# An output projection from f16 high and low parts, with three pieces of work moved in a software pipeline

## The chip, the cores and the metric

One core of one Trainium2 chip runs the whole kernel. The metric is the device time of one execution, in microseconds. In the text PE is TensorE (its weight loads are shown as PEld), DVE is VectorE, ACT is ScalarE, POOL is GpSimd and SP is SyncE, which issues the plain DMAs.

## What is computed

One transformer block on 16 batches of 256 tokens with 256 features, in float32:

```python
x = x + attention(layernorm(x))   # 16 heads of 16: q, k normalised per head, scores squared, causal mask, divided by their sum, then @ Wo.T
x = x + moe(layernorm(x))         # 64 experts, 6 chosen per token, at most 64 tokens an expert (per call), plus a shared expert
```

Attention: `q = norm(x @ Wq.T)`, `k = norm(x @ Wk.T)`, `v = x @ Wv.T`; `attn = (q k / 4)^2` under the causal mask; `o = attn @ v / (sum(attn) + 1e-5)`; the result is `o @ Wo.T`. The part that the change touches is that last product, the output projection.

## The kernel before

**Two phases.** The first goes through the 16 batches in a software pipeline, written out by hand for each engine. The second takes the experts two at a time, in 32 steps: gather the rows of the chosen tokens, two products, combine, scatter with addition to the output.

**The pipeline.** Each engine has a tuple ORDER of pairs (offset, stage). `run` (line 351) goes through it once per step n and calls each stage for batch n + offset: offset 2 is the first layernorm, 1 the projections of q, k and v, 0 scores, squares, masks and value products, -1 normalising, output projection, residual and second layernorm, -2 gate and shared expert, -3 positions and the table of tokens. `pipeline` (line 388) runs steps up to 3, then a hardware loop of two steps per turn for steps 4 to 11, then 12, 13 and a shorter `late` step 14. The rest of batches 12 to 15 is written out in `in_turn` lists. An engine works strictly in the order of its list: a stage that waits for a semaphore holds all that stands behind it on that engine. PE's list is at line 718, ACT's at 937, POOL's at 1078, DVE's at 1381.

**The stages that matter here**, with the lines of the kernel before:

- PE, in the second half of a step: `values` 1 (line 551, f32 products of squared scores with the weighted v), `scores` 2, `variances` (633), `output_projection` (643: four f32 matmuls of 128x256, two records each, line 648), `variance_transposes` (599, line 603), `scores` 3, `project_v` (623: twelve f16 matmuls through `split3`, lines 529 to 531), `values` 2, `shared_down` twice (670), `x2_transposes` (594, line 574 with `row`), `values` 3, `compact` (702). The next step begins with `x_transposes` (577, line 574 with `xn`), `scores` 0 and `count_before` (690, line 696).
- `split3(o, w, xx, first, last)` (line 527) multiplies two f16 pairs in three matmuls: high by high, low by high, high by low.
- ACT: `normalised_copy` (891) copies the transposed, normalised attention output from PSUM to `o_nt` in f32; `squares` (858) squares the scores; `out_copy` (866), `x2_high` (901) and `token_hots` (917, two products with the token numbers).
- POOL: `masks` (1051, the causal mask on the squares of two head pairs at a time, 0 to 7), `rsqrt1` and `rsqrt2` (1067). The list ends `(0, masks, 6), (-1, rsqrt2), (0, masks, 7)`. `values` 3 waits for masks 7, since it waits for `masked3`.
- DVE, in the middle of a step: `low` for k (1188), the softmax's sum, `one_hots` (1357), `weights`, `top8`, then `residual` (1239, waits for the output projection), `norms` (1195, waits for the variance transposes), `moments2`, `variance2`, `eps2` (1260), `keep6`, `invert_norms`, `weigh_v`, `normalise2` (1264), `add_shared` twice, `mark_chosen`, `choice`, `x2_low` (1272), `add_table`; the next step begins with `x_low`. `rsqrt2` waits for `eps2`, `normalise2` for `rsqrt2`, `x2_transposes` for `normalise2`.
- PSUM: the uses of a step take three banks in rotation (USES, line 310). `bank_free` makes PE wait until the use before on the same bank has been read: `count_before` so waits for `x2_low`, `project_v` for `variance_copy` (896), `shared_down` 1 for `norms`, `x_transposes` for `add_shared` 1.

At the start SP loads `wo_s` and four weights of the gate and the shared expert, all on the semaphore `s_in`; PE waits for the five before step 1, and POOL splits the shared down projection into f16 parts (`split_down`, 1044) after step 0.

In the expert phase POOL issues gathers (`gather`, 1110) and scatters (`scatter`, 1117). A gather waits for the one FLIGHT before it to have landed. The summed results go to a ring of 16 pieces `o_s` (line 278) cut out of tiles that are no longer used.

## Time and profile before

| | us |
|---|---|
| median of 3 runs | 487.81 (487.44 to 488.35) |
| the profiled execution's own time | 485.87 |
| its span, first to last instruction | 484.1 |
| what lies around the span | 1.77 |

| engine | busy us, share of the span |
|---|---|
| PE | 420.1 (87%) |
| PEld | 294.1 (61%) |
| DVE | 341.0 (70%) |
| ACT | 287.4 (59%) |
| POOL | 214.7 (44%) |

The times of the sum come from the one profiled execution. Busy PE counts the pipelined tails of matmuls, which overlap the next one: what a matmul costs the engine is read from the distance between the starts of two of them in the timeline. In the timeline a line that ends in a bracket was preceded by idle time of its engine, with what ended it.

### The profile page before, as it was taken

To read this page: it belongs to the slowest core of one execution; us is meant where nothing else is said; L and a number is where in the kernel's file an instruction comes from. 1 tells how busy PE (TensorE), PEld (TensorE's weight loads), DVE (VectorE), ACT (ScalarE), POOL (GpSimd) and SP (SyncE) were. 2 spreads that over 40 slices of the span, in tenths; PEclk is the share of its full clock that TensorE was granted. 3 is DMA by queue.
4 is the path that set the end of the run, shared out by engine and by line. 5 is a ranking of instruction groups with operands and counts; after the bars stand their busy time and mean duration, and the time that the engine had idled before them with its cause. 6 is when DMAs were issued, how large, how long until landed. Compare 5 with 4: busy or idle time off the path is not lost. (4 is left out here: it accounts for less than half of the span.)

```text
span 484.1 us, 13833 instructions
## 1 busy us (share of the span) xinstructions
PE 420.1 (87%) x4848; PEld 294.1 (61%) x4848; DVE 341.0 (70%) x1179; ACT 287.4 (59%) x712; POOL 214.7 (44%) x275
## 2 busy tenths in 40 slices
PE   0467789999999999999999999888776899999693
PEld 0244457767677676676776776656554476767462
DVE  3834556898887888888888888686886757575360
ACT  0335467678776786776867878676433464555241
POOL 3024333423343243433443334224616778788563
PEclk9969799999999999999999999999989999999797
DMA  6345063573551724516335274584614799963423
GB/s 172 121 142 172 26 202 114 161 237 101 163 163 62 222 86 136 173 67 205 110 112 173 94 257 143 158 249 157 217 57 150 235 307 247 290 138 54 73 20 34
DMA packets 76791, 72.58 MB, mean 150 GB/s; under 512 B 6873, under 2 KB 68297, under 8 KB 76745
## 3 DMA queue, kind: packets, MB, share of 16 engines
q1 hardware_dynamic: 70600, 64.25, 42.2%
q0 software_dynamic: 6144, 7.73, 8.8%
q8 instruction: 27, 0.44, 0.4%
q14 instruction: 20, 0.16, 0.1%
HBM read 47.29 MB, written 26.38 MB: 152 GB/s over the span
## 5 line engine op out<-in xcount | busy, mean ns | idle before, releaser
L1057 POOL TENSOR_SCALAR_AFFINE_SELECT a_sq<-a_sq 128x512 f32<-128x512 f32 x128 | 81.2, 644 | 179.0 <-ACT a_sq L863 178.2
L863 ACT ACTIVATE a_sq<-bank 128x384 f32<-128x384 f32 x256 | 107.4, 511 | 15.6 <-PE bank L547 15.2
L529 PE MATMUL bank<-x_hi,w_hi 128*128 128x256 f16 x128 | 37.9, 296 | 6.3 <-DVE x_lo L1186 2.8
L561 PE MATMUL bank<-a_sq,v_w 128*32 128x256 f32 x512 | 40.9, 391 | 0.8 <-POOL a_sq L1057 0.7
L530 PE MATMUL bank<-x_hi,w_lo 128*128 128x256 f16 x128 | 37.9, 296 | 0.0
L531 PE MATMUL bank<-x_lo,w_hi 128*128 128x256 f16 x128 | 37.8, 295 | 0.0
L648 PE MATMUL bank<-wo_s,o_nt 128*128 128x256 f32 x128 | 31.9, 392 | 0.0
L1504 DVE SCALAR_TENSOR_TENSOR k_hl<-q_sq,bank 128x96 f32<-128x96 f32 x32 | 8.1, 254 | 33.5 <-ACT q_sq L969 33.3
L546 PE MATMUL bank<-q_st,k_st 64*128 64x128 f16 x256 | 25.8, 222 | 6.3 <-DMA k_st<-k_stack_d 2.7
L547 PE MATMUL bank<-q_st,k_st 64*128 64x256 f16 x256 | 28.8, 271 | 0.0
L648 PEld LDWEIGHTS bank<-wo_s,o_nt 128*128 128x128 f32 x128 | 23.0, 190 | 8.5 <-issue 6.0
L1065 POOL TENSOR_TENSOR rs<-ve,mhalf 128x2 f32<-128x2 f32 x16 | 11.1, 695 | 38.5 <-DVE ve L1174 38.5
L904 ACT CAST x_hi<-bank 128x512 f16<-128x512 f32 x13 | 7.6, 585 | 34.0 <-PE bank L574 34.0
L1192 DVE SCALAR_TENSOR_TENSOR q_hl<-bank,b_c,q_hl 128x512 f16<-128x512 f32 x16 | 12.0, 751 | 20.9 <-ACT q_sq L889 20.9
L565 PE MATMUL bank<-a_sq,v_w 128*32 128x128 f32 x512 | 25.7, 273 | 0.0
L565 PEld LDWEIGHTS bank<-a_sq,v_w 128*32 128x32 f32 x512 | 16.7, 110 | 11.0
L870 ACT COPY o_t<-bank 128x512 f32<-128x512 f32 x32 | 18.9, 589 | 7.2 <-PE bank L565 7.2
L925 ACT ACTIVATE tok_hot<-lo_hot,token 128x512 f16<-128x512 f16 x30 | 20.6, 758 | 4.2 <-DVE lo_hot L1367 4.2
L586 PE MATMUL bank<-cst,o_t 128*128 128x128 f32 x128 | 20.8, 288 | 2.3 <-DVE x_lo L1186 2.3
L1180 DVE TENSOR_SCALAR xn<-x_all,mv,rs 128x256 f32<-128x256 f32 (+1 forms) x32 | 19.5, 650 | 4.6 <-POOL rs L1065 4.6
L546 PEld LDWEIGHTS bank<-q_st,k_st 64*128 64x128 f16 x256 | 11.2, 93 | 18.5 <-issue 15.4
L1243 DVE TENSOR_TENSOR x_all<-x_all,bank 128x512 f32<-128x512 f32 (+1 forms) x16 | 11.0, 687 | 16.2 <-PE bank L648 16.1
(296 smaller groups left out, 1364.3 us busy)
## 6 DMA issues: line engine op xcount, KB each, us to landing
k_stack_d<-k_hl SPq DMA_DIRECT2D x32, 256.0 KB, 2.5
q_st<-q_stack_d SPq DMA_DIRECT2D x32, 256.0 KB, 3.3
k_st<-k_stack_d SPq DMA_DIRECT2D x16, 512.0 KB, 4.8
w_gu<-in_wgu SPq DMA_DIRECT2D x16, 384.0 KB, 5.3
rows_d<-row SPq DMA_DIRECT2D x16, 320.0 KB, 2.8
x_all<-in_wgu SPq DMA_DIRECT2D x12, 384.0 KB, 5.2
x_all<-in_x SPq DMA_DIRECT2D x16, 256.0 KB, 4.8
q_stack_d<-q_hl SPq DMA_DIRECT2D x16, 256.0 KB, 2.1
```

The costliest lines, as they stand in the source:

```text
L529: pe.matmul(o, w[0], xx[0], start=first, stop=False)
L530: pe.matmul(o, w[1], xx[0], start=False, stop=False)
L531: return pe.matmul(o, w[0], xx[1], start=False, stop=last)
L546: pe.matmul(o[:, 0:128], kk[:, 128:256], qq[:, 128:256], start=True, stop=True, tile_position=(q, 0))
L547: mm = pe.matmul(o[:, 128:384], kk[:, 0:128], qq, start=True, stop=True, tile_position=(q, 0))
L561: pe.matmul(O_BANK[32 * j:32 * j + 32, c:c + 256], v_w[p][:, 0, h, :], a_sq[:, h % 8, 128:384], start=True, stop=False, tile_position=(0, ...
L565: mm = pe.matmul(O_BANK[32 * j:32 * j + 32, c + 128:c + 256], v_w[p][:, 1, h, :], a_sq[:, h % 8, 0:128], start=False, stop=True, tile_posi ...
L586: tr = pe.transpose(home(f"otr{t}", b)[:, 128 * g:128 * g + 128], o_t[:, g, 128 * t:128 * t + 128], ident)
L648: mm = pe.matmul(home("wo", b)[:, 256 * t:256 * t + 256], o_nt[:, c, 128 * t:128 * t + 128], wo_s[:, c, :], start=c == 0, stop=c == 1)
L863: sq = act.activation(a_sq[:, h % 8, :], S_BANK[h % 4][:, 0:384], ACT.Square)
L925: hot = act.activation(tok_of[:, t, :, :], low_of[:, t, :, :], ACT.Identity, scale=token_of(b)[:, t:t + 1])
L1057: m = pool.affine_select(out=a, in_=a, pattern=[[0, 2], [0, 2], [1, P]], compare_op=ALU.is_ge, fill=0.0, base=0, channel_multiplier=-1)
```

## The change

- The output projection: `wo_s` is split once, by POOL in the new `split_out`, into `wo_hi` and `wo_lo` in f16. ACT's `normalised_copy` writes `o_hi` in f16, a new DVE stage `normalised_low` writes `o_lo`, and PE multiplies with `split3`: twelve f16 matmuls for four f32 ones. `wo_s` now lies in the memory of `hi_hot`, which is written later.
- PE's order: `variance_transposes` stands behind `project_v`, `x2_transposes` behind `values` 3.
- ACT's order: `token_hots` stands behind `squares` 7 (before: ahead of `squares` 6), and `out_copy` 1 ahead of `x2_high`.
- DVE's order: `normalised_low` stands behind `low` of k; it is also put into the lists of the last batches.
- Before step 1 PE waits for `setup` 10 (the split of Wo) and no more for `s_in`; before step 2 for `setup` 12.
- FLIGHT goes from 7 to 6, and the ring `o_s` takes `o_hi` and `o_lo` for `o_nt`.

```diff
-FLIGHT = 7
+FLIGHT = 6
...
-        wo_s = sb("wo_s", [P, 2, H])
+        wo_hi = sb("wo_hi", [P, 2, H], F16)
+        wo_lo = sb("wo_lo", [P, 2, H], F16)
...
-        o_nt = sb("o_nt", [P, 2, T])
+        o_hi = sb("o_hi", [P, 2, T], F16)
+        o_lo = sb("o_lo", [P, 2, T], F16)
...
+        wo_s = hi_hot[:].rearrange("p t g e -> p (t g e)").bitcast(F32).rearrange("p (c m) -> p c m", c=2)
...
-        o_s = cut(o_t, *4 * [H]) + [piece for t in (o_n, o_nt, k_sq, *y) for piece in cut(t, H, H)]
-        o_s += [cut(t, H)[0] for t in (x_hi, x_lo)]
+        o_s = cut(o_t, *4 * [H]) + [piece for t in (o_n, k_sq, *y) for piece in cut(t, H, H)]
+        o_s += [cut(t, H)[0] for t in (o_hi, o_lo, x_hi, x_lo)]
...
                 for t in range(2):
                     for c in range(2):
-                        mm = pe.matmul(home("wo", b)[:, 256 * t:256 * t + 256], o_nt[:, c, 128 * t:128 * t + 128],
-                                       wo_s[:, c, :], start=c == 0, stop=c == 1)
+                        tok = slice(128 * t, 128 * t + 128)
+                        mm = split3(home("wo", b)[:, 256 * t:256 * t + 256], (o_hi[:, c, tok], o_lo[:, c, tok]),
+                                    (wo_hi[:, c, :], wo_lo[:, c, :]), c == 0, c == 1)
...
                      (-1, normalised_transposes), (0, values, 1), (0, scores, 2), (1, variances), (-1, output_projection),
-                     (1, variance_transposes), (0, scores, 3), (1, project_v), (0, values, 2), (-2, shared_down, 0),
-                     (-2, shared_down, 1), (-1, x2_transposes), (0, values, 3), (-3, compact))
+                     (0, scores, 3), (1, project_v), (1, variance_transposes), (0, values, 2), (-2, shared_down, 0),
+                     (-2, shared_down, 1), (0, values, 3), (-1, x2_transposes), (-3, compact))
...
-            pe.wait_ge(sem("s_in"), 16 * 5)
+            pe.wait_ge(sem("setup"), 10)
             body(Step(1, 1))
             pe.wait_ge(sem("s_ready"), 1)
-            pe.wait_ge(sem("setup"), 10)
+            pe.wait_ge(sem("setup"), 12)
...
-                act.copy(flat(o_nt[:]), home("ontr", b)[:]).then_inc(sem("ontr_read"), 1)
+                act.copy(flat(o_hi[:]), home("ontr", b)[:]).then_inc(sem("o_hi"), 1)
...
-                     (-1, normalised_copy), (0, squares, 4), (0, out_copy, 0), (0, squares, 5), (1, variance_copy), (-3, token_hots),
-                     (0, squares, 6), (0, squares, 7), (-1, x2_high), (0, out_copy, 1))
+                     (-1, normalised_copy), (0, squares, 4), (0, out_copy, 0), (0, squares, 5), (1, variance_copy),
+                     (0, squares, 6), (0, squares, 7), (-3, token_hots), (0, out_copy, 1), (-1, x2_high))
...
-                if k == 10:
+                if k == 8:
                     act.wait_ge(sem("y_out"), 16 * NB)
...
+            def split_out():
+
+                pool.wait_ge(sem("s_in"), 16 * 5)
+                pool.tensor_copy(flat3(wo_hi[:]), flat3(wo_s)).then_inc(sem("setup"), 1)
                 pool.wait_ge(sem("setup"), 9)
-                pool.tensor_tensor(flat3(wd_lo[:]), flat3(wsd_s[:]), flat3(wd_hi[:]), ALU.subtract).then_inc(sem("setup"), 1)
+                pool.tensor_tensor(flat3(wo_lo[:]), flat3(wo_s), flat3(wo_hi[:]), ALU.subtract).then_inc(sem("setup"), 1)
...
             for n in range(-2, 1):
                 body(Step(n, n % 2))
+            split_out()
             digit_tables()
             split_down()
...
+            def normalised_low(b, p):
+                dve.wait_ge(sem("o_hi"), b + 1)
+                dve.tensor_tensor(flat(o_lo[:]), home("ontr", b)[:], flat(o_hi[:]), ALU.subtract).then_inc(sem("ontr_read"), 1)
...
                      (1, low, "q", q_hl), (-3, add_before), (-2, negative_max), (-3, digits), (1, low, "k", k_hl),
-                     (-2, softmax_sum), (-3, short_digits), (-3, one_hots), (-2, weights), (-2, top8), (-1, residual),
+                     (-1, normalised_low), (-2, softmax_sum), (-3, short_digits), (-3, one_hots), (-2, weights), (-2, top8), (-1, residual),
                      (1, norms), (-1, moments2), (-1, variance2), (-1, eps2), (-2, keep6), (1, invert_norms), (1, weigh_v),
...
-                    (12, digits), (12, short_digits), (12, gated), (12, one_hots), (13, softmax_sum), (13, weights), (13, top8), (13, keep6),
+                    (12, digits), (12, short_digits), (14, normalised_low), (12, gated), (12, one_hots), (13, softmax_sum), (13, weights), (13, top8), (13, keep6),
...
-                    (13, digits), (13, short_digits), (13, hidden_shared), (13, one_hots), (15, residual), (15, moments2), (15, variance2),
+                    (13, digits), (15, normalised_low), (13, short_digits), (13, hidden_shared), (13, one_hots), (15, residual), (15, moments2), (15, variance2),
```

## Rows read from the trace of the kernel before

**Rows 1.** Busy time by engine, steps 3 to 13: window, length, busy time (instructions), PEclk
```profile
88.73:305.78 217.05, 215.15 (x2766) 152.18 (x2762) 181.01 (x616) 160.68 (x375) 80.07 (x121) 1.00 0.47 148
```

**Rows 2.** Timeline of PE, second half of step 8 and start of step 9
```profile
199.06 1.99 PE L648 MATMUL bank<-wo_s,o_nt 128*128 128x256 f32 x8
200.98 0.41 PE L603 MATMUL bank<-cst,var_t 128*128 128x128 f32 x2
201.32 0.23 PE L546 MATMUL bank<-q_st,k_st 64*128 64x128 f16 x2
...
201.76 0.28 PE L529 MATMUL bank<-w_hi,x_hi 128*128 128x256 f16 x1
...
203.17 0.64 PE L561 MATMUL bank<-a_sq,v_w 128*32 128x256 f32 x8
...
205.59 0.63 PE L574 MATMUL bank<-cst,row 128*128 128x128 f32 x4
206.15 0.64 PE L561 MATMUL bank<-a_sq,v_w 128*32 128x256 f32 x8
...
206.93 0.44 PE L712 MATMUL bank<-tok_hot,hi_hot 128*64 128x64 f16 x16
207.31 0.66 PE L574 MATMUL bank<-cst,xn 128*128 128x128 f32 x4
...
208.33 0.20 PE L696 MATMUL bank<-before,one_b 128*128 128x64 bf16 x1
```

**Rows 3.** Timeline of DVE, the same step
```profile
201.22 0.69 DVE L1243 TENSOR_TENSOR x_all<-x_all,bank 128x512 f32 x1 [0.81 <-PE bank L648]
201.82 0.28 DVE L1200 TENSOR_SCALAR qk_var<-bank 128x32 f32<-128x32 f32 x2
...
203.15 0.45 DVE L1262 TENSOR_SCALAR ve<-mv 128x2 f32<-128x2 f32 x1
...
204.71 0.73 DVE L1269 TENSOR_SCALAR row<-x_all,mv,rs 128x256 f32 x2
...
206.87 0.69 DVE L1274 TENSOR_TENSOR x_lo<-bank,x_hi 128x512 f16<-128x512 f32 x1
```

**Rows 4.** Timeline of PE, end of step 2: the last of the shared products, then `x2_transposes`
```profile
87.15 0.27 PE L530 MATMUL bank<-wd_hi,hs_lo 128*128 128x256 f16 x1
87.26 0.27 PE L531 MATMUL bank<-wd_lo,hs_hi 128*128 128x256 f16 x1
87.39 0.63 PE L574 MATMUL bank<-cst,row 128*128 128x128 f32 x4
```

**Rows 5.** Timeline of ACT, step 8: `normalised_copy` and `x2_high`
```profile
197.53 0.58 ACT L894 COPY o_nt<-bank 128x512 f32<-128x512 f32 x1
...
206.25 0.58 ACT L904 CAST x_hi<-bank 128x512 f16<-128x512 f32 x1 [2.68 <-PE bank L574]
```

**Rows 6.** Timelines of PE and DVE, step 0: `variance_transposes` and the `norms` that waited for it
```profile
42.61 0.41 PE L603 MATMUL bank<-cst,var_t 128*128 128x128 f32 x2 [1.03 <-ACT var_t L899]
...
43.05 0.29 DVE L1200 TENSOR_SCALAR qk_var<-bank 128x32 f32<-128x32 f32 x2 [2.17 <-PE bank L603]
```

**Rows 7.** Timeline of POOL, step 8: masks 6, `rsqrt2`, masks 7
```profile
202.94 0.64 POOL L1057 TENSOR_SCALAR_AFFINE_SELECT a_sq<-a_sq 128x512 f32<-128x512 f32 x1 [1.60 <-ACT a_sq L863]
203.68 0.69 POOL L1070 TENSOR_TENSOR rs<-ve,mhalf 128x2 f32<-128x2 f32 x1
204.33 0.64 POOL L1057 TENSOR_SCALAR_AFFINE_SELECT a_sq<-a_sq 128x512 f32<-128x512 f32 x1
```

**Rows 8.** Timelines at the start: PE's first scores of step 1, and POOL's `split_down`
```profile
48.50 0.24 PE L546 MATMUL bank<-q_st,k_st 64*128 64x128 f16 x2 [1.32 <-issue]
...
48.25 1.64 POOL L1049 TENSOR_TENSOR wd_lo<-wsd_s,wd_hi 128x768 f16<-128x768 f32 x1
```

**Rows 9.** Timeline of DVE, behind the pipeline: `residual` of batch 14
```profile
337.08 0.69 DVE L1243 TENSOR_TENSOR x_all<-x_all,bank 128x512 f32<-128x512 f32 x1 [1.17 <-PE bank L648]
```

**Rows 10.** Timeline of POOL, one gather; and all gathers (line 1114) up to landing
```profile
387.16 0.95 POOL L1114 DMA_INDIRECT row<-rows_d,slot_tok  x1 [0.30 <-issue]
...
DMA to landing us min/median/max: 2.9/5.1/6.9
```

More of the change, by code:

```diff
@@ L432, in _ @@
             sp.dma_start(x_all[:, 4:6, :], x_d[2]).then_inc(sem("x_in"), 16)
-            sp.dma_start(wo_s[:], wo.rearrange("(c p) m -> p c m", p=P)).then_inc(sem("s_in"), 16)
+            sp.dma_start(wo_s, wo.rearrange("(c p) m -> p c m", p=P)).then_inc(sem("s_in"), 16)
             for i, (w, m) in enumerate(((wsg, 192), (wsu, 192), (wg, 64))):
@@ L1047, in split_down @@
                 pool.tensor_copy(flat3(wd_hi[:]), flat3(wsd_s[:])).then_inc(sem("setup"), 1)
+                pool.wait_ge(sem("setup"), 11)
+                pool.tensor_tensor(flat3(wd_lo[:]), flat3(wsd_s[:]), flat3(wd_hi[:]), ALU.subtract).then_inc(sem("setup"), 1)
+            def split_out():
+                pool.wait_ge(sem("s_in"), 16 * 5)
+                pool.tensor_copy(flat3(wo_hi[:]), flat3(wo_s)).then_inc(sem("setup"), 1)
                 pool.wait_ge(sem("setup"), 9)
-                pool.tensor_tensor(flat3(wd_lo[:]), flat3(wsd_s[:]), flat3(wd_hi[:]), ALU.subtract).then_inc(sem("setup"), 1)
+                pool.tensor_tensor(flat3(wo_lo[:]), flat3(wo_s), flat3(wo_hi[:]), ALU.subtract).then_inc(sem("setup"), 1)
             def masks(b, p, pair):
@@ L1103, in _ @@
             pool.memset(later, 1.0).then_inc(sem("setup"), 1)
-            pool.wait_ge(sem("setup"), 11)
+            pool.wait_ge(sem("setup"), 13)
             pool.tensor_copy(later[:, 0:64], cst[:, C_LATER:C_LATER + 64]).then_inc(sem("later"), 1)
```

## The prediction

> **What bounds the kernel now.** I read first the busy time by engine, stage for stage, then one step of the pipeline on PE, then what the other engines do around the places that the change touches. Steps 3 to 13 take 217.05 us, 19.73 each, and PE is busy in 215.15 of them at a granted clock of 1.00, the upper level of 2.4 GHz [rows 1]. So a microsecond taken from PE there is worth a microsecond as long as nothing else comes late. DVE follows with 181.01, 16.5 a step. The timeline of PE shows one step without a visible gap [rows 2]; but `x2_transposes` started only at 205.59, because `normalise2` ended at 204.71 + 0.73 = 205.44 [rows 2, 3]. In step 2 the same transposes followed the last shared product by 87.39 - 87.26 = 0.13 us [rows 4]. So DVE's chain from the output projection to `normalise2` is already as long as PE's way to the transposes. The reader should keep that chain in view: `residual`, `norms`, `moments2`, `variance2`, `eps2`, then `rsqrt2` on POOL, with masks 7 behind it, then `normalise2`.
>
> **The output projection on PE.** Four f32 matmuls (eight records) hold PE from 199.06 to 200.98, 1.92 us. The twelve f16 matmuls of `project_v` have the same 128x256 shape and take 203.17 - 201.76 = 1.41 [rows 2]. Saved: 0.51 us a step, if `o_lo` is ready at 199.06.
>
> **Is it?** ACT's copy starts at 197.53 and ends at 198.11 [rows 5]; written in f16 it costs about the same (the f16 cast of `x2_high` took the same 0.58). The new subtraction has the form of `x2_low`, 0.69 us, which began 0.04 after its cast had ended [rows 3, 5]: 198.15 to 198.84. PE follows DVE by 205.59 - 205.44 = 0.15, so 198.99: free by 0.07 us. I count nothing; below, it can't gain; above, see the second rival.
>
> **The subtraction on DVE.** It costs DVE 0.69 and a wait for `o_hi`, together about a microsecond, ahead of the softmax's sum, one-hots, weights and `top8`. Before `residual` DVE stood idle for 0.81 [rows 3], so `residual` starts some 0.2 later than it did, 201.4. That alone would lengthen the chain a little; but the next edit decides it.
>
> **Variance transposes behind the value projection.** With the shorter projection `scores` 3 starts at 199.06 + 1.41 = 200.47. It takes 201.76 - 201.32 = 0.44 [rows 2], so `project_v` starts at 200.91. Its twelve matmuls start 0.11 apart, and a transpose follows the last by 0.13 [rows 4]: 11 x 0.11 + 0.13 = 1.34, so `variance_transposes` starts at 202.25, where it was at 200.98. In step 0 DVE's `norms` waited for it and began 0.44 after its start [rows 6]. So `norms` begins at 202.69 and not at 201.82: 0.87 later, with DVE standing idle before it, because `residual` is over by then. `moments2`, `variance2` and `eps2` don't need `norms`, but they stand behind it in DVE's list. This is the wait that the change adds.
>
> **What is queued behind it.** From `norms` to `eps2` it is 203.15 - 201.82 = 1.33 [rows 3]: `eps2` at 204.02. Its length is a choice. It took 0.45 here, for two numbers a partition, and ended at 203.60, when masks 6 ended on POOL (202.94 + 0.64 = 203.58) [rows 3, 7]. I read this as a wait for POOL, and take 0.17, what is left for such a tiny operation (an estimate after `norms`, 0.28 for two). With masks 6 moved ahead, which ACT makes possible since `token_hots` no longer stands in front of `squares` 6, `eps2` meets an idle POOL. Without that reading it would be 0.45, and 0.28 a step is added. The Trainium skill, "SBUF — State Buffer", "SBUF: two separate sides", says that VectorE and GpSimd share a port pair as an exclusive lock, so that a VectorE operation of the two-port kind is blocked until the GpSimd instruction ends. This trace agrees at `eps2`, to 0.02 us; by that rule `normalise2` would now meet masks 7 and end some 0.1 later than I take it, which the sum does not feel.
>
> Then `rsqrt2`: it followed `eps2` by 0.08 (203.60 to 203.68), and masks 7 followed it by 0.65 and took 0.64 [rows 7]. So 204.19, 204.27, 204.92, 205.56. PE follows POOL by 0.0 to 0.15; I take 0.10: `values` 3 at 205.66.
>
> **`x2_transposes` behind `values` 3.** Without waits PE would reach `values` 3 at 202.25 + 0.34 (the transposes, 201.32 - 200.98) + 0.78 (`values` 2, as long as `values` 3 up to `compact`, 206.93 - 206.15) + 1.34 (the shared products, twelve matmuls) = 204.71 [rows 2, 4]. It waits 0.95 us for masks 7. That is the point: both `values` 3 and `x2_transposes` hang on the chain behind `norms`. `x2_transposes` follows at 206.44, by which time `normalise2` is done (2.89 behind `norms`, less 0.28, plus 0.73: 206.03). It takes 206.15 - 205.59 = 0.56 and `compact` 207.31 - 206.93 = 0.38 [rows 2]: the next `x_transposes` at 207.38, against 207.31. The whole saving on PE has become a stall.
>
> **`count_before`.** It waits for the PSUM bank that `x2_low` reads. From `x2_transposes` to `x2_high` it was 0.66, the cast 0.58, 0.04 to `x2_low`, 0.69 for it [rows 2, 3, 5], 0.15 to PE: 206.44 + 2.12 = 208.56. Without the wait it would be at 207.38 + 208.33 - 207.31 = 208.40. Before, `values` 3 stood in between and hid this. A stall of 0.16.
>
> **A step** so becomes 0.07 + 0.16 = 0.23 us longer. Bounds: 0.1 shorter (projection at 12 x 0.11 = 1.32, PE following at once, no stall at `count_before`), 0.7 longer (`eps2` at 0.45, `o_lo` late by 0.2).
>
> **Edits that I count at nothing.** ACT's `token_hots` and `out_copy` 1: ACT has 160.68 of 217.05 [rows 1], and `compact` now comes behind the wait for masks 7. If that cover were gone, the two products would delay `compact` by some tenths. FLIGHT 6: a gather occupies POOL for 0.95 behind a pause of 0.30, so the seventh comes 6 x 1.25 = 7.5 us behind the first, and landing took 6.9 at most [rows 10]; uncovered, some tenths a gather. The ring `o_s`: its y pieces come two steps earlier, long after y is stored. `split_out`: two POOL instructions on two thirds of the elements of `split_down`, whose subtraction took 1.64 [rows 8], so about 2.3 us, which PE waits for before step 1. There PE was idle 1.32 us before its first scores of step 1 [rows 8], and step 0 gets shorter, as PE no longer waits 1.03 for `variance_copy` there [rows 6]. Cost 0 to 0.8; I take 0. SP issues the same DMAs in the same order.
>
> **The sum.** Steps 3 to 13: 11 x 0.23 = 2.5, less 0.5 since at each of three loop turns PE's branch hides the stall at `count_before`: +2.0. Steps 1 and 2, the same chain without `compact`: +0.4. Step 14: +0.1. Behind the pipeline the subtractions of batches 14 and 15 stand in front of other DVE work and hold it while they wait; `residual` of batch 14 had 1.17 us of slack [rows 9]. Two shorter projections (-0.51 each) against two subtractions (+0.69 each) and that waiting: -1.0 to +1.4, I take +0.4. Together +2.9 us on the profiled execution's 485.87 (span 484.1, 1.77 around it): 488.8. That execution is 1.94 below the median of the three runs; on the median it is 487.81 + 2.9 = 490.7.
>
> **The rivals.** First, *faster*: PE stays the bound and `values` 3 doesn't wait. Then 0.95 a step is not lost: 0.23 - 0.95 = -0.72, times 13 steps, -9.4: 478.4. It needs masks 7 to end by 204.6, that is `norms` no later than 201.75; it decides at the variance transposes. For it: PE's 99% [rows 1]. Against it: DVE's fixed order and [rows 6]. Second, *slower still*: `o_lo` misses its 0.07 us. DVE or ACT slipping by 0.3 stalls PE by 0.2 in each of 13 steps, and `eps2` at 0.45 would add 0.28: 3 to 6 us more, 494 to 497. Third, *nothing to be seen*: the handovers at their lower bounds, -0.1 a step and the tail even, 486.5 to 488.5.
>
> **How the numbers follow.** A measurement of this kernel tells about 0.2%, 1 us, from no change. My forecast, a chain that takes the saving back and a little more, has a chance of 0.5 (own range 488 to 494); the first rival 0.27, the second 0.13, the third 0.1. Faster is the first rival and 0.03 of the third, 0.3; the same is the rest of the third and 0.06 of the forecast, its lower end, 0.13; slower is the other 0.44 of the forecast and the second rival, 0.57. The range leaves out the ends of the first and second rivals: 480 to 495.
>
> **What would show it.** Right: PE busy less than before by some 0.5 us a step, and as much idle time in front of `values` 3, ended by POOL's masks (line 1057); `norms` waiting for the variance transposes in every step; a short idle time before `count_before`, ended by `x2_low`; steps of 19.8 to 20.0. Wrong: steps of 19.0 with PE at 99%, DVE reaching `norms` later than the transposes do, or idle time in front of the output projection.

## The result, and the profile after

The changed kernel takes 494.38 us (median of 4 runs, 489.26 to 495.86), the kernel before 487.62 in the same comparison: a ratio of 1.011 (1.007 to 1.0153), slower by 6.8 us. The forecast was 490.7 with slower the likeliest: the side held, the size did not. The profiled execution is the slowest of the four, 495.86 with a span of 493.9, against 484.1 before. The 9.8 us between the spans divide at three places: up to step 3 90.41 against 88.73 (+1.7), steps 3 to 13 219.57 against 217.05 (+2.5), and what follows 183.9 against 178.3 (+5.6).

First the busy time by engine of the changed kernel, for step 1, step 2, and steps 3 to 13 (answers to [rows 1]; the third from the end is PEclk).

```profile
46.46:70.74 24.28, 19.07 (x175) 12.24 (x176) 12.45 (x34) 11.60 (x25) 10.40 (x14) 0.75 0.44 136
70.74:90.41 19.67, 18.98 (x235) 13.51 (x235) 13.74 (x46) 13.23 (x32) 7.27 (x11) 0.96 0.45 136
90.41:309.98 219.57, 210.31 (x2808) 149.17 (x2806) 189.74 (x630) 162.28 (x376) 82.54 (x121) 1.00 0.46 146
```

In steps 3 to 13 PE is busy 4.84 us less than in [rows 1] and DVE 8.73 more, and the stretch is 2.52 longer: PE now stands idle in front of something. The timeline of PE in step 8, which begins at 190.62 (187.63 before), shows where.

```profile
190.62 0.65 PE L577 MATMUL bank<-cst,xn 128*128 128x128 f32 x4 [0.16 <-issue]
...
202.08 0.28 PE L532 MATMUL bank<-wo_hi,o_hi 128*128 128x256 f16 x1
...
203.50 0.23 PE L549 MATMUL bank<-q_st,k_st 64*128 64x128 f16 x2
...
205.26 0.38 PE L606 MATMUL bank<-cst,var_t 128*128 128x128 f32 x2
205.57 0.64 PE L564 MATMUL bank<-a_sq,v_w 128*32 128x256 f32 x8
...
208.60 0.64 PE L564 MATMUL bank<-a_sq,v_w 128*32 128x256 f32 x8 [0.76 <-POOL a_sq L1068]
209.06 0.40 PE L568 MATMUL bank<-a_sq,v_w 128*32 128x128 f32 x8
209.39 0.66 PE L577 MATMUL bank<-cst,row 128*128 128x128 f32 x4
209.97 0.44 PE L716 MATMUL bank<-tok_hot,hi_hot 128*64 128x64 f16 x16
210.35 0.65 PE L577 MATMUL bank<-cst,xn 128*128 128x128 f32 x4
...
211.45 0.20 PE L700 MATMUL bank<-before,one_b 128*128 128x64 bf16 x1
```

The projection takes 203.50 - 202.08 = 1.42 (1.92 in [rows 2]). The variance transposes start 14.64 us into the step, `values` 3 waits 0.76 for masks 7, and the x2 transposes follow it. The same step on DVE and then on POOL:

```profile
201.16 0.69 DVE L1253 TENSOR_TENSOR o_lo<-bank,o_hi 128x512 f16<-128x512 f32 x1 [0.29 <-ACT o_hi L898]
...
202.15 0.69 DVE L1383 TENSOR_TENSOR hi_hot<-pos_d,dig_hi 128x1024 f16<-128x1024 int16 x1
202.76 1.12 DVE L1383 TENSOR_TENSOR lo_hot<-pos_d,dig_lo 128x1024 f16<-128x1024 int16 x1
203.81 0.78 DVE L1323 TENSOR_SCALAR row<-ex,grec 128x64 f32<-128x64 f32 x2
204.51 0.34 DVE L1316 MAX8 top<-ex 128x8 f32<-128x64 f32 x2
204.77 0.67 DVE L1259 TENSOR_TENSOR x_all<-x_all,bank 128x512 f32 x1
205.68 0.29 DVE L1212 TENSOR_SCALAR qk_var<-bank 128x32 f32<-128x32 f32 x2 [0.24 <-PE bank L606]
...
207.01 0.17 DVE L1278 TENSOR_SCALAR ve<-mv 128x2 f32<-128x2 f32 x1
```

```profile
202.47 0.87 POOL L1068 TENSOR_SCALAR_AFFINE_SELECT a_sq<-a_sq 128x512 f32<-128x512 f32 x1 [3.86 <-ACT a_sq L867]
...
204.89 0.64 POOL L1068 TENSOR_SCALAR_AFFINE_SELECT a_sq<-a_sq 128x512 f32<-128x512 f32 x1 [0.51 <-ACT a_sq L867]
207.27 0.69 POOL L1081 TENSOR_TENSOR rs<-ve,mhalf 128x2 f32<-128x2 f32 x1 [1.74 <-DVE ve L1278]
207.91 0.64 POOL L1068 TENSOR_SCALAR_AFFINE_SELECT a_sq<-a_sq 128x512 f32<-128x512 f32 x1
```

The chain reads off as it was forecast: transposes, `norms` (which waited for them), `eps2`, `rsqrt2`, masks 7 up to 208.55, `values` 3. What the reader should also see is `residual`, the 128x512 sum on `x_all`: it starts right behind `top8`, with no bracket. In [rows 3] it had waited 0.81 for the projection. The waits of steps 3 to 13, added up (total, times, longest; PE first, then DVE), say the same for all eleven steps.

```profile
PE bank L564 <- POOL a_sq L1068: 8.1, 11, 0.8
```

```profile
DVE o_lo L1253 <- ACT o_hi L898: 3.1, 11, 0.3
DVE qk_var L1212 <- PE bank L606: 2.9, 11, 0.3
```

The kernel before has one in their place, DVE waiting for the projection:

```profile
DVE x_all L1243 <- PE bank L648: 8.7, 11, 0.8
```

Outside these steps, the rows of the changed kernel's timelines that matter are `values` 3 in steps 1 and 14 on PE, and on DVE the subtraction of batch 14, its `residual` ([rows 9]) and the sum that gives the slots of the expert phase.

```profile
68.55 0.92 PE L564 MATMUL bank<-a_sq,v_w 128*32 128x256 f32 x8 [2.11 <-POOL a_sq L1068]
...
327.60 0.64 PE L564 MATMUL bank<-a_sq,v_w 128*32 128x256 f32 x8 [2.11 <-POOL a_sq L1068]
```

```profile
339.55 0.69 DVE L1253 TENSOR_TENSOR o_lo<-bank,o_hi 128x512 f16<-128x512 f32 x1 [2.47 <-ACT o_hi L898]
...
344.52 0.68 DVE L1259 TENSOR_TENSOR x_all<-x_all,bank 128x512 f32<-128x512 f32 x1
...
375.05 0.22 DVE L1490 TENSOR_REDUCE slot_f<-bank 128x32 f32<-128x64 f32 x1 [0.20 <-PE bank L843]
```

Counted from the start of step 14 (309.98; 305.78 before), the slots come at 65.07 against 60.70, when the same sum on DVE started at 366.48: 4.4 us of the last stretch's 5.6 are lost before the expert phase begins.

`residual` of batch 14 comes 344.52 - 309.98 = 34.54 us after that start, 31.30 before. The pause in step 14 is not what moved it. The kernel before had a pause there too, ahead of its x2 transposes, and it ended 17.63 us into the step; the one ahead of `values` 3 ends at 17.62.

```profile
323.41 0.63 PE L574 MATMUL bank<-cst,row 128*128 128x128 f32 x4 [1.50 <-DVE row L1269]
```

The time was lost behind the pause. Here is the stretch from its end to `residual` of batch 14, before and then after: it took 16.92 us for 13.67, at a granted clock of 0.80 for 1.00.

```profile
323.41:337.08 13.67, 11.60 (x169) 7.96 (x171) 8.21 (x34) 8.65 (x22) 3.65 (x6) 1.00 0.69 218
```

```profile
327.60:344.52 16.92, 14.98 (x193) 9.92 (x193) 9.70 (x38) 8.80 (x23) 3.83 (x6) 0.80 0.51 159
```

### The profile page after: what moved, and what is told of

Read it like the earlier page. It is cut to its first block, busy times and chain, and to the rows that moved or that the text cites. A ratio compares the mean times of both kernels' runs of the same rounds, so it can differ in the third digit from the quotient of the medians.

```text
span 493.9 us, 13979 instructions
## 1 busy us (share of the span) xinstructions
PE 421.1 (85%) x4912; PEld 294.3 (60%) x4912; DVE 352.0 (71%) x1195; ACT 288.9 (59%) x712; POOL 218.4 (44%) x277
## 4 chain that ended last, share of the span: by engine, by line
PE 64%; issue 9%; DVE 9%; POOL 7%; DMA 6%; ACT 4%; SPq 1%; POOLq 1%; ACTq 0%; DVEq 0%
PE bank L532 8%; PE bank L533 6%; PE bank L534 6%; PE bank L577 6%; PE bank L564 5%; PE bank L804 4%; PE bank L589 4%; POOL a_sq L1068 3%; PE bank L821 3%; PE bank L835 3%; PE bank L549 3%; PE bank L836 3%; PE bank L550 2%; PE bank L669 2%; ACT a_sq L867 2%
## 5 line engine op out<-in xcount | busy, mean ns | idle before, releaser
L1068 POOL TENSOR_SCALAR_AFFINE_SELECT a_sq<-a_sq 128x512 f32<-128x512 f32 x128 | 83.8, 665 | 156.3 <-ACT a_sq L867 155.5
L874 ACT COPY o_t<-bank 128x512 f32<-128x512 f32 x32 | 18.8, 589 | 46.1 <-PE bank L568 46.1
L549 PE MATMUL bank<-q_st,k_st 64*128 64x128 f16 x256 | 26.8, 228 | 6.5 <-DMA k_st<-k_stack_d 2.5
L550 PE MATMUL bank<-q_st,k_st 64*128 64x256 f16 x256 | 30.4, 282 | 0.0
L1076 POOL TENSOR_TENSOR rs<-ve,mhalf 128x2 f32<-128x2 f32 x16 | 11.1, 695 | 40.0 <-DVE ve L1186 40.0
L564 PEld LDWEIGHTS bank<-a_sq,v_w 128*32 128x32 f32 x512 | 10.2, 108 | 24.9 <-POOL a_sq L1068 18.6
L1081 POOL TENSOR_TENSOR rs<-ve,mhalf 128x2 f32<-128x2 f32 x16 | 11.1, 692 | 29.8 <-DVE ve L1278 29.8
L568 PEld LDWEIGHTS bank<-a_sq,v_w 128*32 128x32 f32 x512 | 16.8, 111 | 11.1 <-issue 0.2
L589 PE MATMUL bank<-cst,o_t 128*128 128x128 f32 x128 | 22.3, 304 | 0.6 <-DVE x_lo L1198 0.6
L577 PE MATMUL bank<-cst,xn 128*128 128x128 f32 x64 | 11.7, 311 | 11.4 <-DMA cst<-in_const 10.1
L532 PEld LDWEIGHTS bank<-x_hi,w_hi 128*128 128x128 f16 x128 | 13.6, 106 | 12.3 <-DVE w_lo L1436 4.9
```

The lines of the kernel that those rows point to most:

```text
L532: pe.matmul(o, w[0], xx[0], start=first, stop=False)
L549: pe.matmul(o[:, 0:128], kk[:, 128:256], qq[:, 128:256], start=True, stop=True, tile_position=(q, 0))
L550: mm = pe.matmul(o[:, 128:384], kk[:, 0:128], qq, start=True, stop=True, tile_position=(q, 0))
L564: pe.matmul(O_BANK[32 * j:32 * j + 32, c:c + 256], v_w[p][:, 0, h, :], a_sq[:, h % 8, 128:384], start=True, stop=False, tile_position=(0, ...
L568: mm = pe.matmul(O_BANK[32 * j:32 * j + 32, c + 128:c + 256], v_w[p][:, 1, h, :], a_sq[:, h % 8, 0:128], start=False, stop=True, tile_posi ...
L577: tr = pe.transpose(o[:, 256 * c + 128 * t:256 * c + 128 * t + 128], src[:, t, 128 * c:128 * c + 128], ident)
```

## The experiments

All changed kernels compute the whole result. The table has what was read from each: steps 3 to 13 (and one step, that by eleven), the start of the slots counted from step 14, and the ratio to the kernel before with its interval.

| kernel | steps 3 to 13 | a step | slots | median | ratio |
|---|---|---|---|---|---|
| before | 217.05 | 19.73 | 60.70 | 486.92 to 488.64 in the comparisons below | |
| the change | 219.57 | 19.96 | 65.07 | 494.38 | 1.011 (1.007 to 1.0153) |
| 1 norms late | 215.74 | 19.61 | 63.29 | 487.38 | 0.9991 (0.996 to 1.0022) |
| 2 variance transposes back | 217.50 | 19.77 | 63.76 | 489.25 | 1.0005 (0.9972 to 1.0037) |
| 3 masks 7 first | 216.77 | 19.71 | 63.85 | 492.49 | 1.0076 (1.0047 to 1.0106) |
| 4 f16 projection only | 219.35 | 19.94 | 64.37 | 490.36 | 1.0049 (1.0017 to 1.008) |
| 5 weights later | 210.63 | 19.15 | 61.54 | 481.37 | 0.9875 (0.9833 to 0.9917) |
| 6 and the tail | 210.63 | 19.15 | 61.38 | 479.44 | 0.984 (0.9815 to 0.9865) |
| 7 orders only | 225.13 | 20.47 | 65.17 | 498.7 | 1.0246 (1.0216 to 1.0277) |
| 8 subtraction only | 219.45 | 19.95 | 64.09 | 491.25 | 1.011 (1.0067 to 1.0153) |
| 9 ends | 219.55 | 19.96 | 60.93 | 489.42 | 1.0043 (1.0011 to 1.0074) |
| 10 f32 in the best order | 216.24 | 19.66 | 60.31 | 485.08 | 0.9958 (0.9917 to 0.9999) |
| 11 best with orders of before | 218.10 | 19.83 | 61.42 | 485.4 | 0.9939 (0.9906 to 0.9973) |

Single runs of one kernel lie up to 9 us apart (484.29 to 493.22 for the kernel before), so the steps, read at a granted clock of 1.00 in every profile, separate the theories more sharply than the medians do.

### 1. `norms` behind `eps2`

```diff
-                     (1, norms), (-1, moments2), (-1, variance2), (-1, eps2), (-2, keep6), (1, invert_norms), (1, weigh_v),
+                     (-1, moments2), (-1, variance2), (-1, eps2), (1, norms), (-2, keep6), (1, invert_norms), (1, weigh_v),
```

> The changed kernel with norms moved behind eps2 on DVE; PE's order stays. Theory (the chain that waits for the variance transposes takes the saving back): eps2 no longer stands behind norms, masks 7 ends about 0.8 us earlier in the step, values 3 loses its 0.76 us of idle time, steps of 19.0 to 19.2 instead of 19.96, and the 2.11-us stalls of steps 1 and 14 fall to about 1.2: 480 to 484 us, faster than both kernels. Rival (the subtraction and its wait on DVE make the step longer, whatever stands behind norms): values 3 still waits 0.5 us or more, steps of 19.7 to 20.0, 491 to 495 us.

Measured 487.38 us and 19.61 a step: 0.35 a step better than the change, less than half of what the theory asked, and a time between the two ranges. The added wait is real, but it is not alone. Steps 3 to 13, and PE's wait there:

```profile
86.73:302.47 215.74, 210.95 (x2807) 148.54 (x2806) 190.15 (x630) 162.19 (x376) 82.80 (x121) 1.00 0.48 149
```

```profile
PE bank L564 <- POOL a_sq L1068: 3.7, 11, 0.4
```

`values` 3 still waits for masks 7. `residual` starts 14.15 us into step 8 here as in the changed kernel, behind the same full list on DVE.

### 2. The variance transposes back behind the projection

```diff
-                     (0, scores, 3), (1, project_v), (1, variance_transposes), (0, values, 2), (-2, shared_down, 0),
+                     (1, variance_transposes), (0, scores, 3), (1, project_v), (0, values, 2), (-2, shared_down, 0),
```

> The changed kernel with the variance transposes back right behind the output projection; values 3 stays ahead of the x2 transposes. Theory: norms starts right behind residual, some 0.4 to 0.7 us earlier than in the changed kernel, masks 7 and values 3 with it; steps of 19.2 to 19.5, 482 to 488 us. Rival (the subtraction on DVE is what costs): residual is as late as before and norms gains nothing, steps of 19.8 to 20.0, 491 to 495 us.

Measured 489.25 us and 19.77 a step, between the two ranges. `norms` follows `residual` at once, at 14.74 of the step instead of 15.06, and `values` 3 waits for nothing; but PE stops elsewhere, as experiment 4 shows.

### 3. Masks 7 ahead of `rsqrt2`

```diff
-                     (0, masks, 6), (-1, rsqrt2), (0, masks, 7))
+                     (0, masks, 6), (0, masks, 7), (-1, rsqrt2))
```

> The changed kernel with masks 7 ahead of rsqrt2 on POOL. Theory: masks 7 no longer hangs on eps2, so values 3 loses its 0.76 us of idle time, and the x2 transposes wait for normalise2 instead, which is rsqrt2 (0.65) plus 0.73 behind eps2 as now, or later by what POOL still has of masks 7: they start 0.1 to 0.4 us earlier than in the changed kernel. Steps of 19.5 to 19.9, 486 to 493 us; steps 1 and 14 lose their 2.11-us stalls. Rival (only the subtraction matters): nothing to be seen, 492 to 496 us.

Measured 492.49 us and 19.71 a step. The steps are as the theory has them; the median would fit the rival as well. The theory's second half, on steps 1 and 14, was a miss. The pause ahead of `values` 3 in step 1 went, and one of 1.89 us ahead of the x2 transposes, for `normalise2`, came in its place. Both ends of the chain hang on `eps2`.

### 4. The f16 projection with the orders of before

```diff
-                     (0, scores, 3), (1, project_v), (1, variance_transposes), (0, values, 2), (-2, shared_down, 0),
-                     (-2, shared_down, 1), (0, values, 3), (-1, x2_transposes), (-3, compact))
+                     (1, variance_transposes), (0, scores, 3), (1, project_v), (0, values, 2), (-2, shared_down, 0),
+                     (-2, shared_down, 1), (-1, x2_transposes), (0, values, 3), (-3, compact))
...
-                     (-1, normalised_copy), (0, squares, 4), (0, out_copy, 0), (0, squares, 5), (1, variance_copy),
-                     (0, squares, 6), (0, squares, 7), (-3, token_hots), (0, out_copy, 1), (-1, x2_high))
+                     (-1, normalised_copy), (0, squares, 4), (0, out_copy, 0), (0, squares, 5), (1, variance_copy), (-3, token_hots),
+                     (0, squares, 6), (0, squares, 7), (-1, x2_high), (0, out_copy, 1))
```

> The f16 output projection with its subtraction alone: PE's and ACT's order as in the kernel before. Theory: PE saves 0.5 us a step, but the x2 transposes, which already ended the wait for normalise2 in the kernel before, now start no earlier or 0.2 later, since residual is 0.2 later: steps of 19.4 to 19.9 against 19.73, 482 to 490 us. Rival (the subtraction on DVE costs more than the projection saves): as slow as the changed kernel, 491 to 496 us.

Measured 490.36 us and 19.94 a step: just above the theory's ranges, and in the steps as slow as the whole change. PE's waits in steps 3 to 13:

```profile
PE bank L606 <- ACT var_t L903: 4.8, 11, 0.4
PE bank L577 <- DVE row L1285: 3.8, 11, 0.4
```

The same view of the kernel before lists neither (its x2 transposes followed `normalise2` by 0.15 us [rows 2, 3]). After the shorter projection the variance transposes are due before ACT has copied the variances (0.43 us each time; experiment 2 has this wait too), and the x2 transposes wait 0.35 for `normalise2`. The first takes nearly all of the projection's 0.5 us back; the second makes the step longer than it was. Experiment 8, further down, has the second wait alone, the same 3.8 us, with the f32 projection, and the same steps.

### 5 and 6. `weights` out of the way, and the tail

`residual` follows DVE's list, so the next experiment shortens the list. On top of experiment 1, `weights` goes into the next step, ahead of the low part of q; the tail's lists take the weights of batch 12. Experiment 6 then moves one subtraction of the tail (the second diff).

```diff
-                     (1, low, "q", q_hl), (-3, add_before), (-2, negative_max), (-3, digits), (1, low, "k", k_hl),
-                     (-1, normalised_low), (-2, softmax_sum), (-3, short_digits), (-3, one_hots), (-2, weights), (-2, top8), (-1, residual),
+                     (-3, weights), (1, low, "q", q_hl), (-3, add_before), (-2, negative_max), (-3, digits), (1, low, "k", k_hl),
+                     (-1, normalised_low), (-2, softmax_sum), (-3, short_digits), (-3, one_hots), (-2, top8), (-1, residual),
...
-            in_turn((12, positions), (14, denominators), (14, invert_denominators), (14, divide), (12, add_before), (13, negative_max),
+            in_turn((12, weights), (12, positions), (14, denominators), (14, invert_denominators), (14, divide), (12, add_before), (13, negative_max),
```

```diff
-                    (12, digits), (12, short_digits), (14, normalised_low), (12, gated), (12, one_hots), (13, softmax_sum), (13, weights), (13, top8), (13, keep6),
+                    (12, digits), (12, short_digits), (12, gated), (12, one_hots), (14, normalised_low), (13, softmax_sum), (13, weights), (13, top8), (13, keep6),
```

> The kernel with norms behind eps2, and weights (0.70 us of DVE) moved from in front of residual into the next step, ahead of the low part of q, where DVE stands idle. Theory (since the subtraction came in, residual starts when DVE's list reaches it, at 14.15 us of the step, and no longer when the projection ends, at 12.9): residual starts at 13.45, eps2 at 15.4, masks 7 ends at 16.9, values 3 waits for nothing, and PE bounds the step again: 18.8 to 19.0 us, 480 to 483 us in all, faster than the kernel before. Rival (something else than DVE's list holds the chain, so that norms moved was all there was): steps of 19.4 to 19.7 as with norms behind eps2 alone, 486 to 489 us.

> The kernel with norms behind eps2 and weights moved, and in the work behind the pipeline the subtraction of batch 14 behind the one-hots of batch 12 instead of ahead of gated of batch 12. Theory (that subtraction waits 2.47 us for ACT and holds gated and the one-hots): DVE does them in the wait, the slots are known 1 to 2 us earlier, 1 to 2 us less than the kernel with weights moved alone. Rival (the tail's delay comes from elsewhere): the same time as that kernel within 0.5 us.

Measured 481.37 and 479.44 us, 1.25% and 1.6% faster than the kernel before; the steps, 19.15 us, are a little longer than the 18.8 to 19.0 expected. Steps 3 to 13 of experiment 5, then its `residual` and its `values` 3 in step 8, which begins at 182.22:

```profile
86.11:296.74 210.63, 209.51 (x2808) 149.19 (x2806) 193.23 (x630) 162.15 (x376) 82.65 (x121) 1.00 0.48 151
```

```profile
195.67 0.66 DVE L1259 TENSOR_TENSOR x_all<-x_all,bank 128x512 f32 x1
```

```profile
199.38 0.42 PE L564 MATMUL bank<-a_sq,v_w 128*32 128x256 f32 x4
```

`residual` starts at 13.45, `values` 3 at 17.16 without a bracket, and PE is busy 209.51 of 210.63 us: it bounds the step again. Experiment 6 has the same steps, and is 1.9 us faster by the medians, though the intervals overlap. In its profile the subtraction of batch 14 no longer waits, and from `values` 3 of step 14 to `residual` of batch 14 it is 13.20 us, in experiment 5 14.93. But early in step 14 PE stood idle for 1.20 us ahead of its scores, in experiment 5 for 0.28, so the slots come only 0.16 us earlier, where 1 to 2 were expected.

### 7 and 8. Each half on the kernel before

Experiment 7 gives the kernel before the changed orders of PE and ACT (the lines of experiment 4, the other way round) and nothing else. Experiment 8 gives it the subtraction alone:

```diff
-                act.copy(flat(o_nt[:]), home("ontr", b)[:]).then_inc(sem("ontr_read"), 1)
+                act.copy(flat(o_nt[:]), home("ontr", b)[:]).then_inc(sem("o_hi"), 1)
...
+            def normalised_low(b, p):
+                dve.wait_ge(sem("o_hi"), b + 1)
+                dve.tensor_tensor(flat(o_sub[:]), home("ontr", b)[:], flat(o_nt[:]), ALU.subtract).then_inc(sem("ontr_read"), 1)
```

> The kernel before with the changed orders of PE and ACT alone: f32 projection, no subtraction. Theory (norms waits for the later variance transposes and holds eps2): norms starts at about 15.6 us of the step, eps2 at 16.9, values 3 at 18.5, steps of 20.2 to 20.5, 493 to 497 us. Rival (the subtraction alone is what costs, the orders are neutral): 487 to 490 us.

> The kernel before with the f32 projection and its orders, and with the subtraction on DVE alone: it writes a tile that nothing reads, and the projection waits for it as in the changed kernel (FLIGHT is 6, as the subtraction takes a semaphore). Theory (DVE's list decides when residual starts, and PE's shorter projection is not felt): residual at 14.1 to 14.3 us of the step, steps of 19.9 to 20.1, the same as with the f16 projection and the orders of before, 490 to 493 us. Rival (the projection's 0.5 us is felt there): 0.4 to 0.5 us a step slower than that kernel, 495 to 498 us.

Measured 498.7 and 491.25 us. Steps 3 to 13 of experiment 7, DVE's longest wait in them, and the steps of experiment 8:

```profile
87.04:312.17 225.13, 215.88 (x2763) 153.22 (x2761) 178.34 (x619) 162.29 (x376) 80.33 (x121) 1.00 0.45 142
```

```profile
DVE qk_var L1200 <- PE bank L603: 14.3, 11, 1.4
```

```profile
86.72:306.17 219.45, 215.13 (x2766) 152.20 (x2762) 189.13 (x627) 161.82 (x375) 82.76 (x121) 1.00 0.46 147
```

The orders alone cost 8.08 us in these steps, 0.73 a step, through `norms` waiting 1.3 us each time; the whole is slower than expected, as the slots also come 4.5 us later than before. Set against experiment 7, the change has the f16 projection with its subtraction in addition and is 225.13 - 219.57 = 5.56 us better, 0.51 a step: with the transposes moved, the projection's saving counts in full. The subtraction alone costs 2.40 us, and with the f16 projection in addition (experiment 4) it is 0.10 less: with the orders of before that saving counts for nothing. So each half by itself makes the kernel slower. Together they cost 2.52, about the orders' 8.08 less eleven projections of 0.50: the subtraction's own cost is covered by the wait for the transposes.

### 9. The same wait at both ends

Steps 3 to 13 as in the change; `norms` behind `eps2` in steps 1, 2 and 14 alone, and the tail's subtraction moved as in experiment 6.

```diff
-                run(s, *ORDER)
+                run(s, *(eps_first(ORDER) if isinstance(s.n, int) and s.n in (1, 2) else ORDER))
...
-                run(s, *LATE_ORDER)
+                run(s, *eps_first(LATE_ORDER))
```

> The changed kernel, its steps 3 to 13 as they are: norms stands behind eps2 in steps 1, 2 and 14 alone, and the subtraction of batch 14 behind the one-hots of batch 12. Theory (what the changed kernel lost beyond 0.23 us a step is the same wait in the steps without shared products, and DVE held by the subtraction's wait behind the pipeline): steps 3 to 13 stay at 219.4 to 219.8 us, the pause ahead of values 3 in steps 1 and 14 falls from 2.11 to about 1.2 or less, and the whole takes 4 to 5 us less than the changed kernel: 488.5 to 491.5 us. Rival (that part is the granted clock's fall at the start and the end, whatever the waits): 492 to 496 us.

Measured 489.42 us, 1.0043 against 1.011. Steps 3 to 13 are the change's to 0.02 us, the pauses ahead of `values` 3 in steps 1 and 14 fell to 0.56 and 1.62, and the slots come at 60.93, 4.1 us earlier than in the change. Its subtraction of batch 14 stands directly behind the one-hots, and `residual` follows at 337.15, 30.3 us after step 14's start (34.5 in the change):

```profile
334.12 0.69 DVE L1253 TENSOR_TENSOR o_lo<-bank,o_hi 128x512 f16<-128x512 f32 x1
...
337.15 0.69 DVE L1259 TENSOR_TENSOR x_all<-x_all,bank 128x512 f32<-128x512 f32 x1
```

Experiment 1, which moves `norms` but leaves the tail's subtraction, lies between, at 32.1 us. The stretch from the end of the pause in step 14 to this `residual`, in experiment 1 and then here, shows what each edit did:

```profile
319.65:334.57 14.92, 12.38 (x193) 8.23 (x193) 10.08 (x38) 8.76 (x23) 3.82 (x6) 1.00 0.64 197
```

```profile
323.95:337.15 13.20, 11.12 (x173) 7.64 (x173) 9.88 (x39) 8.25 (x22) 3.19 (x5) 1.00 0.70 215
```

The change took 16.92 us for it. Experiment 1 has the same 193 matmuls there at a granted clock of 1.00 instead of 0.80, and takes 2.0 us less; its pause, 1.67 instead of 2.11, ends only 0.4 earlier. Experiment 9 takes another 1.7 less, which is the subtraction's wait; experiments 5 and 6 differ by the same amount. So part of what the rival names was there: 2.0 us in step 14 are the fall of the granted clock. It went together with the longer pause; whether the pause caused it is not shown. The intervals of this ratio and of the change's just overlap.

### 10 and 11. Which parts the fastest version needs

Experiment 10 is the arrangement of 5 with the f32 projection and no subtraction; experiment 11 is experiment 6 with the orders of PE and ACT of before.

> The fastest arrangement so far without the f16 projection: the f32 projection and no subtraction, with the changed orders of PE and ACT, norms behind eps2 and weights moved into the next step. Theory (with DVE's list out of the way PE is the bound, and the projection's 0.51 us counts in full): steps of 19.4 to 19.6 us, 483 to 486 us, 4 to 6 us slower than with the f16 projection. Rival (DVE's list is all that mattered, and it is even shorter here): steps of 19.0 to 19.2 us, 478 to 481 us.

> The fastest arrangement so far (f16 projection, norms behind eps2, weights moved, the tail's subtraction moved) with the orders of PE and ACT as in the kernel before. Theory (a variance transpose right behind the shorter projection waits 0.43 us for ACT's copy of the variances, and the x2 transposes ahead of values 3 wait for normalise2): steps of 19.4 to 19.6 us, 483 to 487 us, so the moved transposes are what lets the f16 projection's saving through. Rival (the moves are neutral once DVE's list is shorter): steps of 19.1 to 19.2 us, 478 to 481 us.

Measured 485.08 and 485.4 us. Steps 3 to 13 of experiment 10, then PE's waits in those of experiment 11:

```profile
87.44:303.68 216.24, 215.11 (x2763) 153.20 (x2762) 183.48 (x619) 162.29 (x376) 80.24 (x121) 1.00 0.47 148
```

```profile
PE bank L606 <- ACT var_t L903: 4.8, 11, 0.4
PE bank L577 <- DVE row L1285: 2.3, 8, 0.3
```

Without the f16 projection PE is just as full, and the steps are 216.24 - 210.63 = 5.61 us longer, 0.51 each. With the old orders the wait for ACT's copy of the variances is back in all eleven steps and 7.47 us are lost (19.83 a step, 0.2 more than expected). The f16 projection thus brings its 0.51 a step only with the transposes moved and DVE's list cleared. Whether the move gains anything with the f32 projection and the list cleared was not run.

## Why the prediction was right, and where its sizes were off

In steps 3 to 13 the mechanism happened as forecast. Outside them the sum lacked one term and sized another too small; that 494.38 still lies in the stated range, 480 to 495, is owed to the width of that range.

**The projection.** 0.51 us a step forecast, 0.50 measured; `o_lo` held PE nowhere in steps 3 to 13, though [rows 2, 3, 5] left it 0.07 us.

**The chain behind the variance transposes.** `variance_transposes` forecast 14.62 us into step 8 (202.25 less 187.63), measured 14.64; `norms` 15.06 and 15.06; `eps2` at 0.17 us once masks 6 is out of its way, measured 0.17 ([rows 3, 7] had 0.45); `values` 3 18.03 and 17.98; x2 transposes 18.81 and 18.77; the next step 19.75 and 19.73. `normalise2` is over at 18.41 for 18.40, without the 0.1 that meeting masks 7 was thought to add. Masks 7 is over at 17.93, as forecast; the stall is 0.76 and not 0.95, because PE reaches `values` 3 at 17.22 rather than 17.08 and follows POOL by 0.05 rather than 0.10. Without `norms` in the chain, in experiment 1, a step is 0.35 shorter.

**The stall at `count_before`.** The eleven steps came out 2.5 us longer, forecast 2.0, in the pattern of the forecast. Steps 6, 8 and 10, which begin behind a loop turn, are 0.03 to 0.05 longer than before (forecast 0.07), steps 4, 5, 7, 9 and 11 to 13 0.27 to 0.28 (forecast 0.23), step 3 0.44. This stall is what was sized too small, 0.16 for some 0.24: the products behind `count_before` start 1.43 us into those seven steps, and 1.18 to 1.20 into the three and into every one of the steps 3 to 13 of the kernel before. As idle time it shows in step 3 alone, 0.53.

**`residual`: another mis-sized term.** The text has it "some 0.2 later than it did, 201.4", that is 13.77 into the step; it is 14.15, 0.56 later than before. The subtraction pushed `one_hots` under masks 4 on POOL, which the sum had not priced: the second one-hot takes 1.12 instead of 0.68. In the sum it was covered by the later `norms`. In the first rival it was not: that rival made `norms` the deciding point, yet with `norms` out of the chain masks 7 still ended at 17.64, not the 16.97 that it needed. Its price was near: with `weights` gone as well masks 7 ends at 16.94, and a step is 0.58 shorter than before, 0.72 by that rival; experiments 5 and 6 measure 481.4 and 479.4 us for its 478.4.

**Steps 1 and 2, step 14 and the tail: the terms that failed.** Forecast +0.4, +0.1 and +0.4 (-1.0 to +1.4 for the last). Step 14 and the tail lost 4.4 us up to the slots alone, 3.2 of them up to `residual` of batch 14. Two things account for these.

Step 14 has no shared products to cover masks 7, so its pause is 0.76 + 1.34 = 2.1 us. It ends where the pause of the kernel before ended and by itself costs nothing, but behind it PE's granted clock fell (0.50 from 328.20 to 335.00), which no term of the sum had: 2.0 us by the comparison with experiment 1.

The text also named the subtractions that "hold" other DVE work, but not their length: ACT delivers `o_hi` 2.47 us after DVE asks for it, and 0.69 comes on top, against the 1.17 of slack in [rows 9]: 2.0 by that sum, 1.7 measured between experiments 1 and 9. The rest of the stretch is 0.5 shorter than before (13.20 in experiment 9 against 13.67): 2.0 + 1.7 - 0.5 = 3.2.

Steps 3 to 13 and the way to the slots add up to 2.5 + 4.4 = 6.9 us, beside 6.8 between the medians. That agreement is chance: the two profiled executions lie 9.8 apart.

**What was taken as nothing.** `split_out` shows no cost: PE waits 0.90 us for `wo_lo`, yet step 1 begins at 46.46 against 46.52, and PE then stands idle for another 1.99 ahead of its first scores. The order of `token_hots` and FLIGHT show no wait of their own. The second rival, `o_lo` missing its time, gave a time that fits (494 to 497) by a mechanism that did not happen; the forecast's own range (488 to 494) ends just below the 494.38 measured. The time alone would have spoken for the wrong one.

**What stays open.** Steps 1 and 2 took 1.7 us more in the profile, and the expert phase behind the slots 1.3 (118.85 against 117.6). Over all kernels here the latter ranges from 117.2 to 120.9 without following any edit. In step 1 the granted clock was 0.75 against 0.85 before, so how much of that is the pause and how much the clock was not separated. In experiments 2, 4, 7 and 11 step 1 ran at 1.00 throughout and took 18.3 to 21.5 us, against 24.3 in the change and 23.1 before. Nor is it explained why the slots come another 1.1 us later, counted from `residual` of batch 14.

## What to carry to other kernels

An engine that bounds a pipeline at 99% can be one microsecond away from a chain on other engines. Before shortening its work, follow the chain that feeds the end of the step, write down when each list reaches each of its members, and expect the saving only up to the next one that arrives late. When a new instruction goes into a full engine's list, look not only at its own length but at what it pushes the instructions behind it into, and shift something from that list that has slack of half a step: here `norms` and 0.7 us of `weights`, put where nobody waits for them, turned a loss of 1.1% into a gain of 1.25%, and with one subtraction moved in the tail it was 1.6%. Price the first, the last and the drained steps by themselves: the work that covers a wait in a full step is missing there, and the granted clock can differ.

## What the runs showed of the hardware

A DVE instruction can become longer by where it falls. The second one-hot takes 0.68 us in all fifteen batches of the kernel before and of experiments 7 and 10, which have no subtraction. With it, in experiment 8 as in the change, its median is 1.12: it is issued while masks 4 runs on POOL (202.47 to 203.34) and ends 0.54 after it; that mask, issued while the first one-hot still ran, took 0.87 where masks take 0.64 in [rows 7]. The Trainium skill, "SBUF — State Buffer", "SBUF: two separate sides", says that a VectorE operation with two SBUF inputs and a GpSimd operation that reads SBUF lock each other out for whole instructions. The trace agrees with it, the one-hot having two SBUF inputs and the mask reading SBUF; the loss was 0.44 us a step on DVE and 0.2 on POOL.

PE's granted clock fell to the lower level, 1.2 GHz, behind the pause of 2.11 us in step 14 of the change, where four x2 transposes took 1.12 us instead of 0.66, and in the same place of experiment 7. Behind an equal pause in step 1 it fell in the change and stayed at 1.00 in experiment 7. A pause of two microseconds is thus no sure cause of it in these runs.
